# Lane 0's output projection and the start of its next stage inside lane 1's attention

## The diff under test

In all three attention stages, lane 0's output projection, its residual add and the first steps of its next stage (sparse after tok, ffn1 after l1, ffn2 after causal) are handed to `run_schedule` as tasks, which each engine does at the end of named steps, counted from the step in which lane 0's last unit has been normalised; lane 1's units are still running then. After the schedule lane 1 does the same steps one behind the other, until both lanes stand at the same step, and `in_turn` goes on. TensorE does one step of lane 0's next stage inside the schedule and, in ffn1 and ffn2, two more of lane 0's right behind it. On VectorE the stages between two attentions become one generator a lane (`RUNS`), with some steps split or joined for one lane, so that a lane's last add of a stage stands next to the first layernorm of its next stage; GpSimd does ffn1 and causal one lane after the other. No operation on data is added or taken away. The diff, less some of its unchanged lines:

```diff
@@ -100,6 +100,7 @@
 BIAS_COLS = {"ffn0": 0, "ffn1": 64, "ffn3": 128}
+RUNS = [["tok"], ["sparse", "ffn0", "l1"], ["ffn1", "l2", "causal"], ["ffn2", "l3", "ffn3"]]
 STAGES = ["tok", "sparse", "ffn0", "l1", "ffn1", "l2", "causal", "ffn2", "l3", "ffn3"]
...
@@ -546,9 +547,12 @@
-        def run_schedule(st, do):
+        AFTER = {"tok": "sparse", "l1": "ffn1", "causal": "ffn2"}
+
+        def run_schedule(st, do, onward={}):
             units = len(ATT[st])
+            begun = 2 * units + 7
             for step in range(4 * units + 8):
...
@@ -563,6 +567,8 @@
                             do[name](k // 4)
+                for task in onward.get(step - begun, ()):
+                    task()
...
@@ -650,6 +656,8 @@
+            before_lane1 = {}
+
             def attention(st):
...
@@ -737,8 +745,17 @@
                         piece(st, L, what)
+                out = out_heads(st, lanes[0], {"tok": "t_wo", "l1": "l1_wo", "causal": "c_wo"}[st])
+                out_turn, out_weigh = lambda: next(out), lambda: next(out, "end")
+                following = before_lane1[AFTER[st]] = stage_of(AFTER[st], lanes[0])
+                go_on = lambda: next(following)
+                onward = {
+                    "tok": {0: [out_turn], 1: [out_weigh], 8: [go_on]},
+                    "l1": {0: [out_turn], 1: [out_weigh], 4: [go_on]},
+                    "causal": {0: [out_turn], 1: [out_weigh], 3: [go_on]},
+                }[st]
                 run_schedule(st, dict(h=lambda L, what: piece(st, L, what), m=scores, M=scores_diagonal, t=turn_maxima, e=shifted,
-                                      E=shifted_diagonal, w=weigh, s=turn_outputs))
+                                      E=shifted_diagonal, w=weigh, s=turn_outputs), onward)
...
@@ -1069,6 +1086,9 @@
+            def stage_of(st, L):
+                return dict(sparse=sparse, ffn0=ffn0, l2=l2_attn, ffn2=ffn2, l3=l3_attn, ffn1=ffn1, ffn3=ffn3)[st](L)
+
             with pe.Fori(0, TURNS // 2):
...
@@ -1077,12 +1097,14 @@
                         if st not in ATT:
-                            in_turn([dict(sparse=sparse, ffn0=ffn0, l2=l2_attn, ffn2=ffn2, l3=l3_attn, ffn1=ffn1, ffn3=ffn3)[st](L)
-                                     for L in lanes])
+                            steps = [before_lane1.pop(st, None) or stage_of(st, lanes[0]), stage_of(st, lanes[1])]
+                            for lane in {"sparse": (0, 1, 1), "ffn1": (0, 0, 1, 1, 1), "ffn2": (0, 0, 1, 1, 1)}.get(st, ()):
+                                next(steps[lane])
+                            in_turn(steps)
                         else:
                             in_turn([turn_all(st, L) for L in lanes])
                             attention(st)
-                            in_turn([out_heads(st, L, {"tok": "t_wo", "l1": "l1_wo", "causal": "c_wo"}[st]) for L in lanes])
+                            in_turn([out_heads(st, lanes[1], {"tok": "t_wo", "l1": "l1_wo", "causal": "c_wo"}[st])])
                     next_turn(pe, "pe")
...
@@ -1149,10 +1173,19 @@
                         piece(st, L, what)
-                run_schedule(st, dict(h=lambda L, what: piece(st, L, what), e=exponentials, t=shift, o=outputs))
-                for L in lanes:
+                def heads_copy(L):
                     act.wait_ge(*pair.filled(st, L.n, "at"))
                     copy(L.att[0:64, 0, :], pair.view(st, L.n, "at")[0:64, 0:512]).then_inc(*pair.free(st, L.n, "at"))
+
+                following = before_lane1[AFTER[st]] = stage_of(AFTER[st], lanes[0])
+                first_copy, go_on = lambda: heads_copy(lanes[0]), lambda: next(following)
+                onward = {
+                    "tok": {0: [first_copy], 3: [go_on], 7: [go_on], 9: [go_on]},
+                    "l1": {0: [first_copy], 5: [go_on]},
+                    "causal": {0: [first_copy], 4: [go_on]},
+                }[st]
+                run_schedule(st, dict(h=lambda L, what: piece(st, L, what), e=exponentials, t=shift, o=outputs), onward)
+                heads_copy(lanes[1])
...
@@ -1334,13 +1367,18 @@
+            def stage_of(st, L):
+                return dict(sparse=sparse, ffn0=ffn0, ffn1=ffn1, l2=l2, ffn2=ffn2, l3=l3, ffn3=ffn3)[st](L)
+
             with act.Fori(0, TURNS // 2):
                 for side in range(2):
                     enter(side)
                     for st in STAGES:
                         if st not in ATT:
-                            in_turn([dict(sparse=sparse, ffn0=ffn0, ffn1=ffn1, l2=l2, ffn2=ffn2, l3=l3, ffn3=ffn3)[st](L)
-                                     for L in lanes])
+                            steps = [before_lane1.pop(st, None) or stage_of(st, lanes[0]), stage_of(st, lanes[1])]
+                            for _ in range({"sparse": 3, "ffn1": 1, "ffn2": 1}.get(st, 0)):
+                                next(steps[1])
+                            in_turn(steps)
                         else:
...
@@ -1424,7 +1462,12 @@
                     for st in STAGES:
-                        in_turn([stage(st, L) for L in lanes])
+                        if st in ("ffn1", "causal"):
+                            for L in lanes:
+                                for _ in stage(st, L):
+                                    pass
+                        else:
+                            in_turn([stage(st, L) for L in lanes])
                     next_turn(pool, "pool")
...
@@ -1653,6 +1696,17 @@
+            before_lane1 = {}
+
+            def attention_add(st, L):
+
+                if st == "tok":
+                    rows_add(st, L, True, t_bo2[:, :])
+                elif st == "l1":
+                    rows_add(st, L, False, W("l1_bo"))
+                else:
+                    causal_out(L)
+
             def attention(st):
...
@@ -1723,7 +1777,16 @@
                         piece(st, L, what)
-                run_schedule(st, dict(h=lambda L, what: piece(st, L, what), m=maxima, t=shift, c=own_part, s=normalise))
+                run = next(stages for stages in RUNS if stages[0] == AFTER[st])
+                following = before_lane1[AFTER[st]] = one_run(run, lanes[0])
+                add, go_on = lambda: attention_add(st, lanes[0]), lambda: next(following)
+                onward = {
+                    "tok": {1: [add, go_on], 2: [go_on], 4: [go_on], 5: [go_on], 6: [go_on], 9: [go_on]},
+                    "l1": {1: [add, go_on], 2: [go_on], 3: [go_on], 5: [go_on]},
+                    "causal": {1: [add, go_on], 2: [go_on], 4: [go_on]},
+                }[st]
+                run_schedule(st, dict(h=lambda L, what: piece(st, L, what), m=maxima, t=shift, c=own_part, s=normalise), onward)
+                attention_add(st, lanes[1])
...
@@ -1991,7 +2054,8 @@
                     dve.tensor_reduce(S[:, 10, 2 * a:2 * a + 2, 0:1], ps, AX.X, ALU.max, negate=True).then_inc(*maxima_ready.inc(st, n, a))
-                yield
+                    if n == 1 or a == 1:
+                        yield
...
@@ -1999,7 +2063,11 @@
                 yield
+                if n == 0:
+                    yield
                 rows_add(st, L, False)
+                if n == 1:
+                    yield
...
@@ -2127,21 +2199,23 @@
+            def one_run(stages, L):
+
+                for st in stages:
+                    yield from dict(tok=tok, sparse=sparse, ffn0=ffn0, l1=l1, ffn1=ffn1, l2=l2, causal=causal, ffn2=ffn2, l3=l3,
+                                    ffn3=ffn3)[st](L)
+
             with dve.Fori(0, TURNS // 2):
                 for side in range(2):
                     enter(side)
-                    for st in STAGES:
-                        in_turn([dict(tok=tok, sparse=sparse, ffn0=ffn0, l1=l1, ffn1=ffn1, l2=l2, causal=causal, ffn2=ffn2, l3=l3,
-                                      ffn3=ffn3)[st](L) for L in lanes])
-                        if st in ATT:
-                            attention(st)
-                            for L in lanes:
-                                if st == "tok":
-                                    rows_add(st, L, True, t_bo2[:, :])
-                                elif st == "l1":
-                                    rows_add(st, L, False, W("l1_bo"))
-                                else:
-                                    causal_out(L)
+                    for stages in RUNS:
+                        st = stages[0]
+                        steps = [before_lane1.pop(st, None) or one_run(stages, lanes[0]), one_run(stages, lanes[1])]
+                        for _ in range({"sparse": 6, "ffn1": 4, "ffn2": 3}.get(st, 0)):
+                            next(steps[1])
+                        in_turn(steps)
+                        if stages[-1] in ATT:
+                            attention(stages[-1])
                     next_turn(dve, "dve")
```

## What the kernel has to compute

```python
def cross_attn(xcat):                       # tok: twice, for tokens 512 to 1023 and 1024 to 1535
    x1, x2 = jnp.split(layernorm(xcat), 2, axis=0)
    q, k, v = x1 @ Wq.T + bq, x2 @ Wk.T + bk, x2 @ Wv.T + bv      # 8 heads of 8
    ...
    attn = jax.nn.softmax(dots, axis=-1)
    return out @ Wo.T + bo
...
h = _L0_tok_ref(x, ...)                                   # tok: cross attention, 8 heads
h = h + _L0_attn_ref(_layernorm(h, axis=-1), ...)         # sparse: top 153 tokens, scan, convolution
h = h + _L0_ffn_ref(_layernorm(h, axis=-1), ...)          # ffn0: 4 experts, top 2, and a shared MLP
h = h + _L1_attn_ref(_layernorm(h, axis=-1), ...)         # l1: attention, 8 heads, own token masked
h = h + _L1_ffn_ref(_layernorm(h, axis=-1), ...)          # ffn1: layernorm again, 8 experts, top 2
h = h + _L2_attn_ref(_layernorm(h, axis=-1), ...)         # l2: one head, softmax over queries
h = h + _L2_ffn_ref(_layernorm(h, axis=-1), ...)          # causal: 4 heads, rope; then ffn2: 8 experts
h = h + _L3_attn_ref(_layernorm(h, axis=-1), ...)         # l3: one head
h = h + _L3_ffn_ref(_layernorm(h, axis=-1), ...)          # ffn3: 16 experts, top 2, layernorm
return h
```

## The kernel as it stood

| | us |
|---|---|
| median of 3 runs (lowest to highest) | 5770.88 (5768.62 to 5774.48) |
| the profiled execution's own time | 5773.69 |
| its span in the profile | 5771.9 |
| TensorE matmuls busy (share of the span) | 4429.2 (77%) |
| TensorE weight loads busy | 2103.6 (36%) |
| VectorE busy | 3397.1 (59%) |
| ScalarE busy | 2033.6 (35%) |
| GpSimd busy | 622.6 (11%) |

### One profiled run, no edit

How to read it: one execution, slowest core, us unless ns; L and a number is a source line. 1 busy time by engine, 2 the same in 40 slices (tenths; PEclk the granted TensorE clock), 3 DMA queues, 4 the chain that set the end, 5 groups by cost and what they waited for, 6 DMA issues and landing times.

```text
span 5771.9 us, 65648 instructions
## 1 busy us (share of the span) xinstructions
PE 4429.2 (77%) x24088; PEld 2103.6 (36%) x24096; DVE 3397.1 (59%) x8820; ACT 2033.6 (35%) x3779; POOL 622.6 (11%) x670
## 2 busy tenths in 40 slices
PE   4777887778877778678786777867888678786787
PEld 2333433344333443334433344333433334333343
DVE  5665566555665556654566645765456654575655
ACT  2432344423434234342343423434234342352422
POOL 5000020000200002100021000210002100021000
PEclk9886788868888679886797877978689786897868
DMA  4000000000000000000000000000000000000000
GB/s 90 1 1 1 1 8 1 1 1 1 9 1 1 1 1 8 1 1 1 1 9 1 1 1 1 8 1 1 1 1 9 1 1 1 1 8 1 1 1 2
DMA packets 50566, 24.81 MB, mean 4 GB/s; under 512 B 45371, under 2 KB 49595, under 8 KB 49979
## 3 DMA queue, kind: packets, MB, share of 16 engines
q1 hardware_dynamic: 50235, 20.44, 1.6%
HBM read 16.02 MB, written 4.42 MB: 4 GB/s over the span
## 4 chain that ended last, share of the span: by engine, by line
PE 65%; DVE 24%; ACT 6%; issue 3%; POOL 1%; DMA 1%; SPq 0%; DVEq 0%; ACTq 0%
PE pair L702 9%; PE pair L674 7%; PE heads_bank L725 7%; PE pair L505 7%; DVE mc_t L1665 3%; ACT arena L1250 3%; PE pair L510 2%; PE heads_bank L936 2%; PE pair L974 2%; PE turned_bank L702 2%; PE heads_bank L1056 2%; DVE arena L1899 2%; PE pair L855 2%; PE pair L596 2%; PE heads_bank L938 2%
## 5 line engine op out<-in xcount | busy, mean ns | idle before, releaser
L1665 DVE TENSOR_REDUCE mc_t<-pair 128x1 f32<-128x512 f32 (+3 forms) x1504 | 925.6, 656 | 356.2 <-PE pair L674 254.2
L1133 ACT ACTIVATE prob_t<-pair 128x512 f32<-128x512 f32 (+3 forms) x1528 | 801.2, 576 | 750.1 <-PE pair L702 426.2
L674 PE MATMUL pair<-arena 32*128 32x512 f32 (+3 forms) x3008 | 1029.0, 680 | 1.1
L702 PE MATMUL pair<-q_t,arena 32*128 32x512 f32 (+3 forms) x3056 | 967.9, 639 | 0.0
L1354 POOL TENSOR_TENSOR stat<-stat,minus_half 128x4 f32<-128x4 f32 x208 | 225.5, 1086 | 4971.1 <-DVE stat L1603 4869.9
L505 PE MATMUL pair<-xt,w_two 64*128 64x512 f32 (+1 forms) x1792 | 549.0, 737 | 7.6 <-DVE arena L2060 5.0
L725 PE MATMUL heads_bank<-prob_t,arena 128*9 128x512 f32 (+4 forms) x3584 | 454.1, 579 | 22.3 <-ACT prob_t L1133 16.8
L1804 DVE TENSOR_TENSOR arena<-arena,pair 128x1024 f32<-128x1024 f32 (+1 forms) x304 | 347.9, 1187 | 186.2 <-PE pair L855 185.3
L702 PEld LDWEIGHTS pair<-q_t,arena 32*128 32x128 f32 x3056 | 333.8, 192 | 269.3 <-issue 227.8
L674 PEld LDWEIGHTS pair<-arena 32*128 32x128 f32 x3008 | 329.0, 206 | 233.4 <-issue 185.2
L1093 ACT ACTIVATE xt<-pair 128x256 f32<-128x256 f32 (+1 forms) x160 | 102.3, 639 | 704.0 <-PE pair L601 663.1
(11 more groups left out here) (354 smaller groups left out, 7023.3 us busy)
## 6 DMA issues: line engine op xcount, KB each, us to landing
ahead<-in_x SPq DMA_DIRECT2D x18, 384.0 KB, 3.8
w_two<-in_split SPq DMA_DIRECT2D x1, 2992.0 KB, 11.2
skew<-prob_t SPq DMA_DIRECT2D x1, 2264.0 KB, 26.5
whole<-in_whole SPq DMA_DIRECT2D x1, 2099.0 KB, 7.8
out<-rows SPq DMA_DIRECT2D x16, 128.0 KB, 2.0
scan_t<-skew SPq DMA_DIRECT2D x1, 1224.0 KB, 6.5
prob_t<-in_split SPq DMA_DIRECT2D x2, 273.0 KB, 3.0
rope<-in_whole SPq DMA_DIRECT2D x8, 64.0 KB, 2.8
```

Of the source, the lines that this page charges most:

```text
L674: mm = pe.matmul(ps[:, 0:cols], q[strip(h), it * P:(it + 1) * P], k[strip(h), 0:cols], start=True, stop=st != "causal")
L702: mm = pe.matmul(ps[:, c0:512], k[strip(h), jt * P:(jt + 1) * P], q[strip(h), c0:512], start=True, stop=st != "causal")
L1133: act.activation(pb, ps, ACT.Exp, scale=0.25 if st == "causal" else 1.0).then_inc(*pair.free(st, i, "e", jt, h))
L1665: dve.tensor_reduce(neg, ps, AX.X, ALU.max, negate=True).then_inc(*pair.free(st, i, "m", it, h))
```

## Expected

TensorE was taken to bound the attention stages and starve behind them. Gains of 17 and 5 us less 3 us gave net 19 us a turn, 152 us in eight turns: 5619 us, predicted as 5620, range 5540 to 5710 us.

## On the chip

About level: a run takes 0.23% more time than it did.

| | before | after |
|---|---|---|
| median of 13 runs (lowest to highest), us | 5774.13 (5768.62 to 5780.79) | 5785.59 (5782.27 to 5791.58) |
| span of the profiled execution, us | 5771.9 | 5782.8 |
| TensorE matmuls busy, us | 4429.2 | 4499.5 |
| VectorE busy, us | 3397.1 | 3404.8 |
| mean granted TensorE clock | 0.807 | 0.810 |

The ratio after to before is 1.0023, with a 95% interval of 1.0015 to 1.0032: 11 us slower, where 150 us faster were forecast.

What follows compares the result with a forecast made beforehand.

Steps and rivals of the forecast that it cites:

- TensorE starves behind each attention: Behind tok, l1 and causal: both lanes' serial projections, adds and layernorms make TensorE wait 10.4, 12.2 and 4.7 us for transposes.
- half of each joint comes back, 17 us a turn: Stretches behind the attentions: moving lane 0's half of the chain gains 5 us behind tok, about 8 behind l1, 4 behind causal.
- the tasks cost the attentions 3 us a turn in all: Inside the attentions: in-order VectorE and ScalarE reach maxima and exponentials later and hold PSUM banks longer, 3 us a turn.
- the strongest way to a slower kernel: Attentions: each of some 18 inserted tasks stops TensorE 1.5 us, 27 us a turn against 22 gained, about 5811 us; slower 0.06.
- The clock as a small bonus: Joints behind the attentions: the clock may add a little gain, as matmuls leave stretches at 0.60; no size given.
- the vector order brings 5 us a turn: Plain joints between stages: lane 0's layernorm can start before lane 1's add, perhaps 5 us a turn gained.

## Review

### Why the prediction was wrong

**The main cause.** The change holds two opposite effects of about the same size. The vector order by lanes makes the kernel faster by 105 us (5668.9 us with it alone, 5773.7 before). The placing of lane 0's work inside lane 1's attention makes it slower by 114 us (5888.0 us with it alone), and by 117 us on top of the vector order. Together they leave 11 us of loss. I had forecast the first at 40 us of gain (5 us a turn) and the second at 112 us of gain (14 us a turn net).

**That TensorE starves behind each attention: right.** The waits were there and most of them shrank: those for the next stage's transposes fell from 570.6 to 446.8 us in the whole span (532.4 us with the vector order alone).

**That half of each joint comes back, 17 us a turn: too high.** Against the vector order alone, the joints behind tok, l1 and causal gave back 3.5, 5.0 and 1.2 us, 9.7 us a turn. The chain of one lane alone is nearly as long as that of both: in the second turn it takes 10.5 us from lane 1's turned heads to the next transposes behind tok (13.0 us before, with both lanes) and 13.3 us behind l1 (14.8 us before). TensorE still waits 6.9 us of this behind tok and 6.4 us behind l1. Two chains side by side cost little more than one, so that taking one out earns little.

**That the tasks cost the attentions 3 us a turn in all: the step that failed.** They cost 22.3 us a turn: 10.8 in tok, 7.9 in l1 and 3.6 in l2 and causal together. What I had named, that lane 0's tasks make VectorE and ScalarE come late to lane 1's maxima and exponentials while PSUM banks are held, is there; its size was wrong, and the clock came on top. The runs split the 22.3 us. With only the projection and the add inside, the attentions cost 2.4 us a turn more than with the vector order alone (in tok of the second turn 1.7 us, which is what its own matmuls take there, 0.63 and 1.10 us). The layernorm and the other vector and scalar steps of the next stage add 10.1 us (3.1 in tok, 4.4 in l1, 2.6 in causal; in l1 up to 3.4 of it can be the clock, with 6.8 us more at half speed). The feature transposes with their copies add the last 9.8 us (6.8 in tok, 3.0 in l1, none in causal).

These 10.1 us hardly show as waits. In one stretch of tok, lane 0's add and layernorm hold VectorE for 2.7 us; the same matmuls of TensorE take 6.16 us there instead of 4.38 us, at full clock and with 0.24 us idle, because fewer of them run side by side. Over the three attentions (with l2) TensorE's idle time grew by only 3.6 of the 22.3 us a turn. So the strongest way to a slower kernel that I had named, some 18 tasks that each stop TensorE for 1.5 us (27 us a turn), came near in size and not in kind: in tok of the second turn there is one such stop, of 1.69 us, for ScalarE's copy of the transposed features.

Of the 9.8 us up to 7.4 us can be the granted clock, half of the 9.6 and 5.1 us less at half speed. Before, tok's attention ended at full speed; now, behind that 1.69 us wait, the clock is at half for 6.8 us. Taking the 12 transposes and their copies out of tok made its attention 6.1 us shorter in that turn (158.6 to 152.5 us), with 7.3 us less at half clock: half of this, 3.7 us, is the most that the clock can have cost, 1.7 us is the wait and 0.8 us the transposes, 6.2 us in all. The Trainium skill, on the page "TensorE: Matmul & The Clock Gate", section "Terms", prices the time at reduced clock in just this way, time x (1 - K/N), where K/N is the granted share. The traces agree with it as an upper bound: with the same instructions sparse took 7.6 us more for 17.9 us more at half clock, and tok's attention in the kernel before 2.2 us more for 8.9 us (150.2 against 148.0 us). With the transposes out of all three attentions the kernel took 5733.0 us against 5785.6, so they carry 53 of the 117 us.

**The clock as a small bonus: right for the whole change, wrong for the insertion.** The mean clock rose from 0.807 to 0.810, and a turn spends 275 us at half clock instead of 280. But that is the vector order's doing: with it alone a turn has 254 us at half clock, and the insertion brings 21 us of them back (306 us without the vector order). I took the joints' low clock as a place to leave and the attention's high clock as given, and it is not given. Also, a gain in one stretch can be lost in the next one through the clock. With the transposes out of tok alone the kernel took 5780.2 us, a gain of only 5 us, since sparse took 59.8 us in two turns and 66.4 to 67.5 us in six, with the same instructions and a clock of 0.76 against 0.65.

**That the vector order brings 5 us a turn: right in sign, too low.** It brought 12.6 us a turn. I counted only the earlier layernorm. In l2 it also took away a TensorE wait of 1.9 us ahead of 64 matmuls, which had run at half clock (421 ns each) and then ran at full clock (275 ns): 8.3 us in all, and l2 and causal together shrank from 101.9 to 93.4 us.

**What stays open.** With only the projection and add inside the attentions, the kernel lost 51 us to the vector order alone. Most of it, 4.8 of 6.9 us a turn, is sparse at the lower clock; without it the kernel would be at some 5680 us (an estimate: 5719.8 less eight times 4.8). Which form sparse takes goes with the moment of the clock's fall, as the last section says; what sets that moment was not tested. Nor is it shown whether the fall in tok's attention follows from the 1.69 us wait or from the short bf16 transposes ahead of it, since both went out together. In l1 of the second turn the clock falls behind a wait of 0.9 us and 4 us before lane 0's transposes, so there they are not what starts it.

### What to carry to other kernels

Work moved from a starved joint into a stretch that TensorE bounds is paid there at its full price, while the joint gives back only what its chain of latencies shortens: half of two parallel chains earned 3.5 us behind tok for 10.8 us in it. Look at the engine that empties PSUM, too: a run of small vector instructions, 2.7 us on end between two row maxima, cost TensorE 1.8 us, of which it waited for 0.2. Time two independent parts of a change apart: here -105 and +114 us looked like "no effect". Before counting a TensorE wait at its own length, look at the granted clock on both sides of it, as taking out waits of 1.7 and 1.9 us went with 6 and 8 us less.

### What was not expected of the hardware

The granted clock of one stretch took two forms within one execution of one program: 211 matmuls in 60 us at a mean clock of 0.76, and 211 in 68 us at 0.65, one turn later. In all 64 turns of the eight traces the clock falls to half during the same 3.0 us wait of TensorE in sparse (in one turn 0.2 us behind it), and the form goes with the moment of the fall, counted from the first kdiag transpose. Up to about 22.3 us the clock is back after 6.8 us (33 turns); from there to 22.61 us only after 20.5 or 23.9 us (11 turns, the long form); from 22.63 us on after 3.4 us (20 turns). One short and one long turn lie at 22.31 us, so the lower edge is not sharp. This regularity was read from the traces, and no run shifted the moment on purpose.

A kernel whose turns alternate between such forms had the wider spread: 5769.84 to 5789.85 us in ten runs, against 5782.27 to 5791.58 in thirteen of the whole change, whose traced turns were all of the short form. A difference of 10 us between two such kernels says little of their instructions. The Trainium skill, on the page "TensorE: Matmul & The Clock Gate", section "A second HAM failure mode: psum-queue depth-cycling", tells of a kernel whose clock swings as TensorE idles briefly between groups of matmuls. Here the traces show falls at the end of a wait of 1.9 us, 0.6 us behind one of 1.7 us and, in l1, 0.8 us behind one of 0.9 us, but none behind waits of 1.2 and 1.55 us earlier in l1: the length of one wait does not decide it.
